# Gamma and beta of the expert tiles on VectorE instead of GpSimd, with VectorE's tile loop written out

**Profiler page.** One profiled execution on the slowest core, in us unless ns is written; L12 is line 12 of the kernel. 1 busy time (PEld: TensorE's weight loads), 2 busy tenths in 40 slices (PEclk: granted clock), 3 DMA queues, 4 the chain that ended last, 5 costly groups with the idle time before them and its releaser, 6 DMA issues. The chain is left out here.

```text
span 1080.9 us, 61936 instructions
## 1 busy us (share of the span) xinstructions
PE 944.7 (87%) x24871; PEld 774.4 (72%) x24872; DVE 777.4 (72%) x4012; ACT 620.6 (57%) x2240; POOL 245.2 (23%) x728
## 2 busy tenths in 40 slices
PE   5766539999359999999999999999999999999972
PEld 3554415555238888888888888888888888888861
DVE  4888453444367877877878778778778787787767
ACT  4353213333116777777777777777777777777740
POOL 3344163666521111111111111111111111111110
PEclk9698679999769999999999999999999999999985
DMA  9700722111100000000000000000000000000000
GB/s 298 247 1 0 89 105 37 38 35 30 35 20 2 0 0 0 0 0 0 0 0 0 0 0 0 0 0 0 0 0 0 0 0 0 0 0 0 0 2 19
DMA packets 31603, 25.88 MB, mean 24 GB/s; under 512 B 10205, under 2 KB 24426, under 8 KB 31322
## 3 DMA queue, kind: packets, MB, share of 16 engines
q1 hardware_dynamic: 30074, 22.49, 8.1%
q0 software_dynamic: 1504, 3.09, 0.9%
HBM read 19.91 MB, written 5.66 MB: 24 GB/s over the span
## 5 line engine op out<-in xcount | busy, mean ns | idle before, releaser
L1289 PE MATMUL pair<-prob,enc_gate 128*128 128x24 bf16 x9216 | 272.0, 183 | 0.0
L1289 PEld LDWEIGHTS pair<-prob,enc_gate 128*128 128x128 bf16 x9216 | 250.6, 96 | 0.8
L1240 POOL TENSOR_TENSOR hall<-state,halves 128x4 f32 (+1 forms) x256 | 51.8, 202 | 636.3 <-DVE state L1437 636.3
L1353 ACT ACTIVATE bent<-enc_pre,hp 128x128 f32<-128x128 f32 x512 | 177.7, 394 | 8.4
L1377 DVE TENSOR_TENSOR prob<-prob 128x16 f32<-128x16 f32 x512 | 89.6, 175 | 88.0 <-ACT prob L1369 79.2
L1314 PE MATMUL pair<-enc_gate,ident_bf 128*128 128x384 bf16 x526 | 126.6, 323 | 0.0
L1307 PEld LDWEIGHTS pair<-V_rows,bent 128*32 128x32 f32 x8192 | 120.9, 111 | 0.0
L1369 ACT ACTIVATE prob<-pair,neg_max 128x16 f32<-128x16 f32 x256 | 70.3, 275 | 79.3 <-DVE neg_max L1433 79.3
L1307 PE MATMUL pair<-V_rows,bent 128*32 128x1 f32 x8192 | 115.6, 171 | 0.0
L1403 DVE TENSOR_TENSOR args<-enc_pre,hp 128x256 f32<-128x256 f32 x256 | 108.9, 425 | 4.8 <-ACT hp L1350 0.4
L1298 PE MATMUL pair<-bent,V_rows 128*32 128x128 f32 x2048 | 109.0, 285 | 1.1
(11 more groups left out here) (245 smaller groups left out, 1617.3 us busy)
## 6 DMA issues: line engine op xcount, KB each, us to landing
W_sb<-in_L_ffn_W_dram SPq DMA_DIRECT2D x8, 1024.0 KB, 9.3
rows<-slots_in SPq DMA_DIRECT2D x31, 64.5 KB, 1.8
slots_in<-zeros SPq DMA_DIRECT2D x1, 1984.0 KB, 20.2
moe_g<-in_L_ffn_gamma_dram SPq DMA_DIRECT2D x1, 1024.0 KB, 19.8
moe_b<-in_L_ffn_beta_dram SPq DMA_DIRECT2D x1, 1024.0 KB, 12.9
gathered<-y_tok SPq DMA_DIRECT2D x8, 128.0 KB, 2.6
resid<-in_x_dram SPq DMA_DIRECT2D x1, 512.0 KB, 4.2
ctx_tok<-in_ctx_dram SPq DMA_DIRECT2D x1, 512.0 KB, 5.5
```

The costliest lines, as they stand in the source:

```text
L1289: last = e.matmul(gate_copies(c, g), enc_gate[:, g * CHUNKS + q, i, at:at + H], parts.broadcast_to([P, COPIES, PARTS, GB]), start=False, s ...
L1353: e.activation(bent[:, g, j, :], enc_pre[:, g * GB + j, :], ACT.Tanh, bias=hp[:, g, j:j + 1])
```

**Old kernel.**

- median of 3 runs: 1084.0 us (1083.69 to 1085.1)
- the profiled execution's own time: 1082.67 us
- its span: 1080.9 us
- busy: TensorE, VectorE, ScalarE, GpSimd: 944.7, 777.4, 620.6, 245.2 us
- first and last sum with beta (L1025): 175.6 and 290.6 us from the span's start
- first use of the gathered rows (L1000): 297.76 us
- first instruction of the recurrence (L1254): 323.54 us

**Computes.**

```python
x = x + L0_xcond(layernorm(x), ctx, cond)      # bidirectional minGRU stack
x = x + L0_ffn(layernorm(x))                   # experts, below
x = x + L1_xcond(layernorm(x), ctx, cond)      # attention GRU, 32 steps x 4 blocks
x = x + L1_ffn(layernorm(x))                   # quantised linear layer

def L0_ffn(x):                                  # D = 128, F = 512, E = 16, K = 2
    probs = softmax(x @ Wr + br)
    vals, idx = top_k(probs, K)
    combine = (vals / vals.sum()) at idx, else 0
    for ei in range(E):
        h = silu(x @ W1[ei]) * (x @ W3[ei])
        y = h @ W2[ei]
        y = (y - mean(y)) * rsqrt(var(y) + EPS) * gamma[ei] + beta[ei]
        out = out + combine[:, ei:ei + 1] * y
    return out
```

**Change tried.** Product with gamma and sum with beta move from GpSimd's step to VectorE's `norm_apply`, right behind the normalisation. VectorE reads the expert's number itself; its loop over rings is written out over the 31 tiles. GpSimd keeps the power and the scatter.

```diff
             @block.vector
             def _(e):
+                e.wait_ge(s_tile_expert, 1)
+
...
-                def norm_apply(tile, v):
-                    wait(e, s_y_mul, tile(-1))
-                    e.wait_ge(s_y_rstd, tile(1))
+                def norm_apply(t):
+                    v, u = t % 2, t % RING
+                    ex = e.value_load(tile_expert[0:1, t:t + 1], min_val=0, max_val=E - 1)
+                    e.wait_ge(s_y_rstd, t + 1)
                     e.tensor_scalar(y_norm[:, v, :], y_ps[v], y_aggr[:, v, 0:1], y_rstd[:, v:v + 1],
                                     ALU.subtract, ALU.mult).then_inc(s_y_norm, 1)
-
-                def step(tile, u):
-                    v = u % 2
-                    if exists(tile(-2)):
-                        norm_stats(lambda n: tile(n - 2), v)
-                    e.wait_ge(s_act, tile(1))
-                    wait(e, s_hiddenT_ps, tile(-1))
-                    e.wait_ge(s_u, tile(1))
-                    e.tensor_tensor(hidden[:, v, :], act[:, v, :], u_ps[v], ALU.mult).then_inc(s_hidden, 1)
-                    if exists(tile(-2)):
-                        norm_apply(lambda n: tile(n - 2), v)
-
-                tiles(e, step)
-                for t in (LAST - 1, LAST):
-                    norm_stats(lambda n: t + n, t % 2)
-                    norm_apply(lambda n: t + n, t % 2)
+                    e.wait_ge(s_y_norm, t + 1)
+                    e.tensor_tensor(y_mul[:, v, :], y_norm[:, v, :],
+                                    moe_g[:, bass.ds(ex, 1), :].rearrange("p e h -> p (e h)"), ALU.mult).then_inc(s_y_mul, 1)
+                    wait(e, s_stored[u], 16 * (t // RING))
+                    e.wait_ge(s_y_mul, t + 1)
+                    e.tensor_tensor(y_out[:, u, :], y_mul[:, v, :],
+                                    moe_b[:, bass.ds(ex, 1), :].rearrange("p e h -> p (e h)"), ALU.add).then_inc(s_y_out, 1)
+
+                e.wait_ge(s_affine_w, 32)
+                for t in range(SLOT_TILES + 2):
+                    if t >= 2:
+                        norm_stats(lambda n: t - 2 + n, t % 2)
+                    if t < SLOT_TILES:
+                        e.wait_ge(s_act, t + 1)
+                        wait(e, s_hiddenT_ps, t - 1)
+                        e.wait_ge(s_u, t + 1)
+                        e.tensor_tensor(hidden[:, t % 2, :], act[:, t % 2, :], u_ps[t % 2], ALU.mult).then_inc(s_hidden, 1)
+                    if t >= 2:
+                        norm_apply(t - 2)
...
             @block.gpsimd
             def _(e):
-                e.wait_ge(s_tile_expert, 1)
-                e.wait_ge(s_affine_w, 32)
                 e.wait_ge(s_answer, 16)
 
                 def step(tile, u):
                     v = u % 2
-                    ex = e.value_load(tile_expert[0:1, bass.ds(tile(0), 1)], min_val=0, max_val=E - 1)
                     wait(e, s_y_norm, tile(-1))
                     e.wait_ge(s_y_var, tile(1))
                     e.tensor_tensor(y_rstd[:, v:v + 1], y_var[:, v:v + 1], minus_half[:, 0:1], ALU.pow).then_inc(s_y_rstd, 1)
-                    wait(e, s_y_out, tile(-1))
-                    e.wait_ge(s_y_norm, tile(1))
-                    e.tensor_tensor(y_mul[:, v, :], y_norm[:, v, :],
-                                    moe_g[:, bass.ds(ex, 1), :].rearrange("p e h -> p (e h)"), ALU.mult).then_inc(s_y_mul, 1)
-                    wait(e, s_stored[u], tile(-u) * 4)
-                    e.wait_ge(s_y_mul, tile(1))
-                    e.tensor_tensor(y_out[:, u, :], y_mul[:, v, :],
-                                    moe_b[:, bass.ds(ex, 1), :].rearrange("p e h -> p (e h)"), ALU.add).then_inc(s_y_out, 1)
                     e.wait_ge(s_y_out, tile(1))
                     t = tile(0)
                     e.indirect_dma_start(y_tok.ap(),
```

**Forecast.** GpSimd's 3.83 us round was taken as the bound, then TensorE at 3.62 us a tile. TensorE's waits (2.5 us) and the larger end backlog put the last sum 8.5 us earlier; 1084.0 - 8.4 = 1075.6 us, range 1072.5 to 1081.0.

**After the run.** The kernel now needs 0.57% less time.

| | before | with the change |
|---|---|---|
| median | 1085.35 us (6 runs, 1083.69 to 1087.64) | 1078.72 us (6 runs, 1077.76 to 1080.58) |
| ratio, 95% interval | | 0.9943 (0.9932 to 0.9954) |
| span of the profiled execution | 1080.9 us | 1076.8 us |
| first turn of rows to first use of the gathered rows | 297.11 - 163.17 = 133.94 us | 292.42 - 165.64 = 126.78 us |
| from there to the end of the span | 783.8 us | 784.4 us |

The ratio says 6.2 us faster (5.0 to 7.4); the two medians lie 6.6 us apart. (The table of before gives 297.76 us for the first use of the gathered rows; the line's first instruction is the one at 297.11.)

What follows compares the result with a forecast made beforehand.

Steps and rivals of the forecast that it cites:

- GpSimd's round: Expert stage, each tile: without product and sum, GpSimd's round falls from 3.83 us to about 3.2 us, hand-overs included.
- The strongest way to slower: VectorE keeps its 1.97 us wait beside the new operations: round about 4.5 us, time 1103 us; chance of slower 0.08.
- TensorE bounds the stage: Expert stage after the change: TensorE sets the pace, four tiles in 14.50 us, 3.62 us each.
- this term: Loop of the expert stage: six rounds of four tiles reach 264.3 instead of 266.78, 2.5 us from TensorE's waits.
- the end of the stage: From tile 28 to the last sum: GpSimd's backlog shrinks, the larger part of the gain; last sum near 282, 8.5 us earlier.
- What follows: After the experts: everything keeps its length, so the 8.4 us gain passes whole into the kernel's time.

**Why the prediction was right in direction and main mechanism, and its gain too large.**

The kernel became 6.2 us faster (ratio 0.9943, 0.9932 to 0.9954; 1078.72 us) where 8.4 us and 1075.6 us were forecast; the time lies within the range given, 1072.5 to 1081.0. Of the 3.1 us between 1078.72 and the forecast, 1.35 come from the kernel before, which took 1085.35 us over six runs and not the 1084.0 of the three from which the forecast subtracted. The main cause: product with gamma and sum with beta stood in GpSimd's round (power, wait for the normalisation, product, sum, scatter), which took 3.83 us a tile and held back the whole expert stage. On VectorE the same chain of five steps takes 3.28 us, short enough that another pace, 3.62 us, takes over, and thirty tiles pass in 106.8 us instead of 115.1. With the two operations moved and VectorE's loop over rings of four kept, the same stretch took 106.8 us and the kernel 0.9927 of the time; with the loop written out and the operations left on GpSimd it took 115.4 us and the kernel 1.0009. So the move is all of it and the written-out loop none.

Step by step:

- GpSimd's round falls from 3.83 to about 3.2 us: right. Where it shows, at the last tiles, it was 3.28 us. The five steps still follow one another, only closer: from the start of the normalisation to the product 0.55 us instead of 0.65, from product to sum 0.48 instead of 0.68, from sum to scatter 0.58 instead of 0.74, from scatter to power 1.07 instead of 1.09, from power to the next normalisation 0.60 instead of 0.69. VectorE does a sum in 0.293 us where GpSimd took 0.454, a factor of 1.55; most of the rest is hand-overs. The Trainium skill, page "GPSIMD Engine Reference", section 4.1 Engine selection, advises VectorE for elementwise work and puts GpSimd at about twice VectorE's time for operations with two inputs. Measured here, at 128 elements a partition, the factor is the smaller 1.55.
- The strongest way to slower was that VectorE would keep its 1.97 us wait for the power beside the new work: it did not. The waits for the power fell from 50.4 us (28 times) to 2.7 us (3 times). In the time that it had waited out VectorE now does the product and the sum itself, and since the chain has room below the pace of the stage, the power is mostly ready when VectorE comes to it.
- After that TensorE bounds the stage at 3.62 us a tile: the pace was right. Six rounds of four took 86.37 us against 87.0 forecast and 89.52 before, 3.62 us a tile in the first five; the sixth, which ends behind the loop, was 0.6 us shorter, and so this term gave 3.15 us and not 2.5. That "TensorE bounds" it was only half right. Turning each tile's rows twice on TensorE cost nothing (ratio 0.9937), so TensorE has a gap there, ahead of the down product, which starts 0.23 to 0.25 us after the end of ScalarE's copy in the second to fourth tile of every ring of four. The pace is a ring of down product, gate product, silu, copy of the turned hidden rows, next down product, over TensorE and ScalarE, 3.43 us. A chunk of the down product computed twice lengthened it to 3.63 to 3.67 us and the kernel's time to 0.9973 of that before; no run lengthened ScalarE's part alone. At every fourth tile something else holds TensorE (4.10 and 4.13 us with and without the extra chunk); the reading of three experts' numbers stands there, but it was not taken out, and at tile 28, where it stands too but behind the loop, the distance was 3.58 us. So the cause of the longer fourth step stays open.
- The mis-sized step is the end of the stage. From the turn of tile 28 to the last sum 17.7 us were forecast and 18.81 measured (23.86 before): 5.05 us gained instead of 6.1. Two more tiles and two last GpSimd rounds were sized nearly right (6.82 and 6.57 us against 6.8 and 6.4). That leaves 4.5 us in the forecast from the turn of the last tile, 30, to tile 28's sum, and this took 5.42. In the trace tile 28's mean stands behind tile 27's sum on VectorE, 0.8 us after its down product is done, and its power behind tile 27's scatter, 0.6 us after the variance it needs. Moving work onto an engine that runs in order delays what stands behind it there, and the forecast had not charged that. The two misses partly cancel, which is luck: loop and end together gave 8.2 us where the forecast's terms add up to 8.6 (it wrote 8.5 and subtracted 8.4).
- What is left of the difference is not shown to come from the change. In the profiled execution the first four tiles took 15.33 us, with a mean granted clock of 0.59 over the first 8 us of the stage, against 14.09 us before (0.78); with the operations moved alone they took 14.53 us, and with the change and the rows turned twice 14.40 us. From the first turn of rows to the first use of the gathered rows the gain in that trace is 7.2 us; in those two, against the same trace of before, it is 8.3 and 8.2. The timed gain of 6.2 us (5.0 to 7.4) holds the 7.2; whether 8.4 would be right for an average start is left open. What follows kept its length as forecast (784.4 us, and 783.8 before).

Moving the product alone gave 0.9936 with 1.8 us more in the stretch of sums than moving both, while six rounds of four took the same 86.37 us. The move's first operation brought GpSimd's round (3.58 us) under the pace of 3.62; the second shortened only the end of the stage. So more gain in the loop was no longer to be had on GpSimd; only the last tiles still went at GpSimd's round (3.28 us).

**What to carry to other kernels.**

Add up one round of the engine with the strictest order, waits for others included, and compare it with the rounds of the others where those run undisturbed: the gain of shortening it ends at the next round, here after the first of two operations. Then look at the end of the stage by itself, tile by tile and in each engine's order, because the backlog there gave more (5.05 us) than the loop (3.15 us). And before calling an engine the limit, add work to it in two places: an engine in a ring with another can have gaps in which work is free, as a second turn of the rows was here and a fifth chunk of the down product was not.

**What was not expected of the hardware.**

A second 128x128 transposition behind the first started 0.10 us after it, though the profile lists 0.27 us for each, and it pushed nothing back. The granted clock at the start of the stage differed between executions of like work: after some 15 us of idle TensorE (14.69 us before, 15.94 with the change) it had a mean of 0.78 in one and 0.59 in the other over the first 8 us of the stage, and the first four tiles took 14.09 and 15.33 us. In the six experiments that mean was 0.63 to 0.77.
